# Full-height low weights, streamed constants in the wide attention stage, and state tables loaded one stage earlier

**Profiler page.** The page is one execution under the profiler, slowest core; times in us unless marked ns, Lnnn a source line. Parts: engine busy times, 40 slices in busy tenths (PEclk is TensorE's granted clock), DMA queues, the critical chain, the costliest instruction groups (busy, mean ns, idle before and its releaser), DMA issues. The chain is left out here.

```text
span 2395.8 us, 27044 instructions
## 1 busy us (share of the span) xinstructions
PE 1797.4 (75%) x8652; PEld 1357.0 (57%) x8652; DVE 1111.6 (46%) x2614; ACT 659.4 (28%) x1144; POOL 579.7 (24%) x514
## 2 busy tenths in 40 slices
PE   5886487758992399999368989887268889349994
PEld 3554365448991267777237575666245566237773
DVE  1124234455443478878346455473633444461113
ACT  0111122115661443332043425341011222003331
POOL 0002435322440000000002202021145576313330
PEclk9557698877995599999768888995578888559997
DMA  3001310011112200000100000000022332201112
GB/s 68 0 0 11 111 36 8 8 35 54 55 48 83 76 9 1 1 1 1 51 1 1 0 0 0 0 0 3 21 72 92 118 118 70 31 9 35 38 37 79
DMA packets 82506, 82.79 MB, mean 35 GB/s; under 512 B 38272, under 2 KB 62550, under 8 KB 82167
## 3 DMA queue, kind: packets, MB, share of 16 engines
q1 hardware_dynamic: 73724, 65.38, 9.7%
q0 software_dynamic: 6912, 15.34, 2.2%
q10 hardware_dynamic: 1787, 1.02, 0.2%
HBM read 69.97 MB, written 11.75 MB: 34 GB/s over the span
## 5 line engine op out<-in xcount | busy, mean ns | idle before, releaser
L145 POOL TENSOR_TENSOR norm_rstd<-norm_var_eps,minus_half 114x4 f32<-114x4 f32 x34 | 36.5, 1075 | 701.5 <-DVE norm_var_eps L133 701.1
L534 POOL TENSOR_TENSOR kblock<-qkT,c_mask 128x228 f32<-128x228 f32 (+1 forms) x128 | 108.3, 880 | 346.7 <-DVE qkT L2420 238.4
L617 DVE TENSOR_REDUCE negmax<-psum 114x6 f32<-114x684 f32 x96 | 83.5, 870 | 142.5 <-PE psum L558 142.5
L576 PE MATMUL psum<-vals,probsT 114*114 114x17 f32 (+1 forms) x1152 | 126.7, 253 | 10.8 <-ACT probsT L608 10.8
L576 PEld LDWEIGHTS psum<-vals,probsT 114*114 114x114 f32 x1152 | 124.1, 181 | 18.9 <-issue 9.0
L599 ACT ACTIVATE probs<-probs 114x684 f32<-114x684 f32 x96 | 74.0, 771 | 205.6 <-DVE probs L621 205.6
L2075 DVE TENSOR_TENSOR_SCAN state<-decay,drive 128x456 f32<-128x456 f32 x96 | 105.5, 1098 | 11.2 <-ACT decay L1978 11.1
L558 PE MATMUL psum<-kblock,qkT 128*114 128x228 f32 (+2 forms) x384 | 100.7, 409 | 9.9 <-POOL kblock L534 5.0
L543 PE MATMUL psum<-c_ident 128*114 128x384 f32 x256 | 97.6, 504 | 0.0
L1880 PE MATMUL psum<-product,c_ident 128*128 128x456 f32 x192 | 89.7, 550 | 0.6 <-DVE product L2084 0.6
L568 PE MATMUL psum<-c_ident,probs 114*114 114x114 f32 x576 | 74.4, 266 | 19.6 <-ACT probs L599 11.8
(11 more groups left out here) (493 smaller groups left out, 4565.5 us busy)
## 6 DMA issues: line engine op xcount, KB each, us to landing
mix_staged<-i_w_dram SPq DMA_DIRECT2D x32, 288.0 KB, 2.9
plane_raw<-b_w_dram SPq DMA_DIRECT2D x16, 384.0 KB
mix_staged<-i_w_dram SPq DMA_DIRECT2D x16, 384.0 KB, 5.3
back<-rows_out SPq DMA_DIRECT2D x16, 342.0 KB
plane_raw<-b_w_dram SPq DMA_DIRECT2D x8, 576.0 KB
mixed<-i_w_dram SPq DMA_DIRECT2D x16, 288.0 KB
mixed<-i_w_dram SPq DMA_DIRECT2D x8, 384.0 KB
mix_staged<-i_w_dram SPq DMA_DIRECT2D x16, 192.0 KB, 3.2
```

Source lines behind the costliest of these rows:

```text
L534: ins = pool.tensor_tensor(att.kblock[:, b, c, :, :], kT[:, c, cols(b)].unsqueeze(1).to_broadcast(shape), att.mask[:, :].unsqueeze(2).to_b ...
L576: mm = pe.matmul(att.context(u)[:, n, :], att.probsT[:, u % 2, n, :], att.vals[:, u // 2, u % 2 * UNIT_HEADS + n, :], start=True, stop=True)
L617: v.tensor_reduce(att.negmax[:, u % 2, :].rearrange("t (a n) -> t a n", a=2), att.pair(2 * (u % 2)), AX.X, ALU.max, negate=True)
```

**Starting point.**

- median of 3 runs: 2407.44 us (2399.41 to 2416.61)
- profiled execution, its span: 2397.6 us, 2395.8 us
- busy: PE, PEld, DVE, ACT, POOL: 75%, 57%, 46%, 28%, 24% of the span
- wide stage, first to last matmul: about 62 to 190 us
- its waits of PE, all four turns: for x_rest (L237), for probs (L404), for probsT (L409): 10.0, 9.5, 3.2 us
- gated and rotary stages: about 1200 to 1610 us, 1750 to 2030 us
- matmuls of 64 rows at L241: gated, rotary, wide: 48, 32, 16
- matmuls of 64 rows at L250: gated, rotary, wide: 48, 16, 16

**Computes.**

```python
h = _L0_tok_ref(x, ...)                       # patches to tokens
h = jnp.concatenate([h, txt], axis=1)         # 16 x 114 x 192
h = h + _L0_attn_ref(_layernorm(h), W_qkv, b_qkv)   # "wide" attention: one head of 192
h = h + _L0_ffn_ref(_layernorm(h), ...)       # 12 heads of 16, then 8 experts, 2 per token
h = h + _L1_attn_ref(_layernorm(h), ...)      # state-space scan, 16 states
h = h + _L1_ffn_ref(_layernorm(h), ...)       # gated heads of 64
h = h + _L2_attn_ref(_layernorm(h), ...)      # attention from positions
h = h + _L2_ffn_ref(_layernorm(h), ...)       # int8 product
h = h + _L3_attn_ref(_layernorm(h), ...)      # rotary heads of 16
h = h + _L3_ffn_ref(_layernorm(h), ...)       # 8 mixed experts, 2 per token
```

**Patch.**

1. The low weights of the last 64 channels stand in 128 partitions, like the high ones, and the fifth matmul of each product takes 128 rows of them against the whole `x.rest`.
2. The wide stage streams constants through TensorE at three places of each turn: three matmuls of 384 columns after the transposes of the tokens, three after the scores, one after the transposes of the probabilities.
3. The 96 transfers of the state tables are issued in the wide stage and no longer in the first heads stage.

```diff
--- before.py
+++ after.py
@@ -196,8 +196,7 @@
     def __init__(self, sb, name, columns):
         self.raw = sb(f"{name}_raw", [128, 2, columns])
         self.hi = sb(f"{name}_hi", [128, 2, columns], F32R)
-        self.lo = sb(f"{name}_lo", [128, columns], F32R)
-        self.lo_rest = sb(f"{name}_lo_rest", [REST, columns], F32R)
+        self.lo = sb(f"{name}_lo", [128, 2, columns], F32R)
 
     def load(self, sp, source, loaded):
 
@@ -210,9 +209,7 @@
         return act.activation(self.hi[:, :, :], self.raw[:, :, :], ACT.Copy)
 
     def low(self, v):
-        v.tensor_tensor(self.lo[:, :], self.raw[:, 0, :], self.hi[:, 0, :].bitcast(F32), ALU.subtract)
-        return v.tensor_tensor(self.lo_rest[:, :], self.raw[0:REST, 1, :], self.hi[0:REST, 1, :].bitcast(F32),
-                               ALU.subtract)
+        return v.tensor_tensor(self.lo[:, :, :], self.raw[:, :, :], self.hi[:, :, :].bitcast(F32), ALU.subtract)
 
 
 class SplitColumns:
@@ -236,18 +233,18 @@
 
     pe.matmul(out, w.hi[:, 0, m], x.hi[:, :], start=True, stop=False)
     pe.matmul(out, w.hi[:, 0, m], x.lo[:, :], start=False, stop=False)
-    pe.matmul(out, w.lo[:, m], x.hi[:, :], start=False, stop=False)
+    pe.matmul(out, w.lo[:, 0, m], x.hi[:, :], start=False, stop=False)
     pe.matmul(out, w.hi[:, 1, m], x.rest[:, :], start=False, stop=False)
-    return pe.matmul(out, w.lo_rest[:, m], x.rest[0:REST, :], start=False, stop=True)
+    return pe.matmul(out, w.lo[:, 1, m], x.rest[:, :], start=False, stop=True)
 
 
 def product_by_rows(pe, out, x, t, w, m, more=False):
 
     pe.matmul(out, x.hi[:, t], w.hi[:, 0, m], start=True, stop=False)
-    pe.matmul(out, x.hi[:, t], w.lo[:, m], start=False, stop=False)
+    pe.matmul(out, x.hi[:, t], w.lo[:, 0, m], start=False, stop=False)
     pe.matmul(out, x.lo[:, t], w.hi[:, 0, m], start=False, stop=False)
     pe.matmul(out, x.rest[:, t], w.hi[:, 1, m], start=False, stop=False)
-    return pe.matmul(out, x.rest[0:REST, t], w.lo_rest[:, m], start=False, stop=not more)
+    return pe.matmul(out, x.rest[:, t], w.lo[:, 1, m], start=False, stop=not more)
 
 
 
@@ -354,7 +351,7 @@
         total = sb("total", [T, GROUP])
         inv = sb("inv", [T, GROUP])
         w_loaded, w_high, w_split = (load_sem(n) for n in ("w_loaded", "w_high", "w_split"))
-        bias_scaled = load_sem("bias_scaled")
+        bias_scaled, tables_loaded = load_sem("bias_scaled"), load_sem("tables_loaded")
         names = ("xn_ready", "xT_psum", "xT_high", "xT_split", "qk_psum", "qk_ready", "v_psum", "v_ready", "scores_psum",
                  "max_ready", "probs_ready", "probsT_psum", "probsT_ready", "context_psum", "h_done")
         s = {n: sem(n) for n in names}
@@ -366,6 +363,8 @@
                 w.load(sp, a["a_wqkv"], w_loaded)
                 sp.dma_start(bqk[:, :], a["a_bqk"]).then_inc(w_loaded, 16)
                 sp.dma_start(bv[:, :], a["a_bv"]).then_inc(w_loaded, 16)
+                tables_sent = load_state_tables(sp, a, core.state_tables, tables_loaded)
+                sp.wait_ge(tables_loaded, 16 * tables_sent)
 
             @block.gpsimd
             def _(pool):
@@ -383,6 +382,7 @@
                     pe.wait_ge(s["xn_ready"], turn(i))
                     transpose_for_experts(pe, core, bank[0:2], xn, s["xT_psum"])
                     pe.wait_ge(s["h_done"], turn(i, 0))
+                    stream_constants(pe, core, bank[4][0:T, 0:384], 3)
                     pe.wait_ge(s["xT_split"], turn(i))
                     for j in range(4):
                         mm = product_by_columns(pe, bank[2 + j][0:C, 0:N], w, slice(j * C, (j + 1) * C), xT)
@@ -399,10 +399,12 @@
                             mm = pe.matmul(bank[0][0:T, cols(b)], qkT[:, c, cols(b)], qkT[:, 2 + c, cols(b)],
                                            start=(c == 0), stop=(c == 1))
                     mm.then_inc(s["scores_psum"], 1)
+                    stream_constants(pe, core, bank[4][0:T, 0:384], 3)
                     pe.wait_ge(s["probs_ready"], turn(i))
                     for b in range(GROUP):
                         mm = pe.transpose(bank[1][0:T, cols(b)], probs[:, b, :], core.ident[0:T, 0:T])
                     mm.then_inc(s["probsT_psum"], 1)
+                    stream_constants(pe, core, bank[4][0:T, 0:384], 1)
                     pe.wait_ge(s["v_ready"], turn(i))
                     pe.wait_ge(s["probsT_ready"], turn(i))
                     for b in range(GROUP):
@@ -732,7 +734,6 @@
         att = Heads(core, sb, sem, 16, core.mask16)
         router = Router(sb, sem, "router")
         w_loaded, ones_ready = load_sem("w_loaded"), load_sem("ones_ready")
-        tables_loaded = load_sem("tables_loaded")
         names = ("xnn_ready", "xT_psum", "xT_ready", "q_psum", "k_psum", "v_psum", "q_ready", "k_ready", "v_ready",
                  "oT_psum", "oT_ready", "out_psum", "zn_ready", "zn_kept", "zT_psum", "zT_ready", "logits_psum",
                  "logits_read", "gates_done")
@@ -748,7 +749,6 @@
                 sp.dma_start(w_router[0:REST, 1, :], a["b_wrouter"][HIGH:D, :]).then_inc(w_loaded, 16)
                 sp.dma_start(affine[:, :], a["b_affine"]).then_inc(w_loaded, 16)
                 sp.dma_start(routing.affine[:, :], a["b_affine2"]).then_inc(w_loaded, 16)
-                tables_sent = load_state_tables(sp, a, core.state_tables, tables_loaded)
                 for e in range(EARLY):
                     planes.load(sp, a, e)
                 with sp.Fori(0, TURNS) as i:
@@ -757,7 +757,6 @@
                     sp.dma_start(kept[:, :, 0:D], zn[:, :, :]).then_inc(s["zn_kept"], 16)
                     sp.dma_start(kept[:, :, D:WIDE_ROW], zn[:, :, HIGH:D]).then_inc(s["zn_kept"], 16)
                 sp.wait_ge(s["zn_kept"], TURNS * 32 + START)
-                sp.wait_ge(tables_loaded, 16 * tables_sent)
 
             @block.gpsimd
             def _(pool):
```

**Effect.** Change in run time: -4.1%.

The kernel after took 2309.49 us (median of 4 runs, 2298.18 to 2313.07), against 2407.64 us before, 98 us less: a ratio of 0.9585, interval 0.9553 to 0.9618. The profiled execution took 2310.39 us with a span of 2308.5 us, 87.3 us less than the span before.

The account below looks back on a forecast made before the run. TensorE was taken to set the wide stage's pace, almost wholly at the lower clock. Savings of 30 + 29 + 6 + 20 = 85 us off 2407 gave about 2325 us, range 2292 to 2362.

Parts of the forecast that it names:

- the wide stage's clock comes from the streams: Wide stage: streams fill its two longest waits per turn and bring 2.4 GHz for most work; up to 45 us, 30 taken.
- the tables free the expert weights: First heads stage: tables issued in the wide stage delay nobody, GpSimd splits experts early, TensorE's 31.14 us idleness goes; 29 us.
- 6 more by the clock of the next turn: First heads stage: the next turn's products no longer run at the lower clock; 6 us.
- the 64-row matmuls cost their products extra time: 96 column and 80 row products in three stages: about 0.25 us extra each, up to 44 us, 20 taken.
- The strongest way to a slower time: Clock stays low, streams outlast waits by 13 us, later stages lose 20, early weight splitting eats the 29: 2420 us.

**Why the prediction was right, and which of its terms were not.**

The prediction was 2325 us, between 2292 and 2362; the kernel took 2309.49 us, 98 us less than before, where 85 were forecast (2407 less 85 is 2322, written as about 2325). The direction and the three places held. The order did not: the forecast put the tables first (35 us), the streams second (30) and the 64-row matmuls last (20); made alone, the three parts gave 22, 21 and 57 us.

**The main cause.** Half of the saved time lies in the wide stage, which fell from 145.3 to 101.3 us in the profiled executions (44.0 of 87.3 us), and most of that is TensorE's clock: granted 0.54 before, 0.86 after, with the streamed products added and yet 24.5 us less of busy time. Two parts of the change bring it, and overlap. Full-height low weights alone brought the stage to 115.0 us at 0.67, the streamed constants alone to 116.4 us at 0.79; the whole change gave 44.0 us, not the sum of 59.2.

**Step: the wide stage's clock comes from the streams, worth 30 us.** The streams alone gave the 28.9 us that it counted. As an account of the whole stage the step missed: it left out what the matmuls of 64 rows did to the clock. In each column product (five matmuls of 456 columns, the fifth of 64 rows) the row of starts broke around the fifth: 0.51, 0.62 and 0.49 us between starts instead of 0.38. With these breaks the clock came late or not at all. In eight turns of two kernels with the old products and no streams, it rose inside the column products in five, 8.3 to 8.8 us after their start; in the first turn before the change TensorE was recorded busy without a pause for 20 us and was granted 0.50 all along. With full height alone the starts ran on unbroken, and 2.4 GHz came in every turn, 3.6 to 4.9 us into the products.

What breaks the row of starts is the change of height and not the 64 rows: four 64-row matmuls placed together took 0.99 us in all, the change back included. With the four of each turn's column products placed so, behind the sixteen of full height, the wide stage took 123.2 us at a granted 0.64, and the clock rose 4.3 us into the first turn's products. It had risen there before the first 64-row matmul started, so the runs do not say whether the breaks or the half-height work delayed the clock before. Of the 30.3 us of full height alone, about 10 are, by estimate, the spared breaks themselves (16 column products at 0.49 us, 16 row products at the 0.17 us by which their period fell at 2.4 GHz, 1.35 to 1.18 us), which leaves 20 for the clock.

The Trainium skill, page "TensorEngine Tiling (Array Packing)", section "Key Properties", says that changing the tiling mode, not merely the tile, drains TensorE. If a 64-row matmul between full ones is such a change, which no trace here shows by itself, the breaks of 0.51 and 0.62 us agree with it. The page "TensorE: Matmul & The Clock Gate" of the Trainium skill, section "What's actually happening", says that the default state is throttled and that activity releases the throttle. The trace agrees: the clock rose only behind a run of matmuls. It adds that a stretch which the profile shows as wholly busy was released much later, or not at all, while every fifth matmul had 64 rows.

**Step: the tables free the expert weights, 29 us, and 6 more by the clock of the next turn.** The mechanism held: with the tables alone moved, SyncE sent the expert weights at once, GpSimd split them right behind its previous work, and TensorE's wait before the router's transposes fell from 31.14 to 6.54 us. The size was too large twice. Every later turn of that stage has a wait of 6.5 us at this place, which belongs to the norm and stays, so 24.6 us were there to be had and the stage lost 24.4. And the next turn's column products took 9.62 us with the tables alone, against 9.29 before; with the whole change they took 8.36 us, but that turn as a whole took 75.1 us against 74.6. They begin at the lower clock with the long wait ahead of them or without it, so the 6 us were nothing.

**Step: the 64-row matmuls cost their products extra time, 0.25 us each, of which 20 us are saved over three stages.** The right mechanism, too small a figure: the forecast read 0.10 us of later start and 0.10 us of longer run off the rows and took 0.25 us. In the gated stage the period of a column product fell from 2.19 to 1.80 us, 0.39 us, as the matmul behind the 64-row one had been held up as well. The gated and rotary stages lost 11.5 and 14.2 us, 25.7 together, without the wide stage's share. 48 products at 0.39 us would be 18.7 us in the gated stage alone, but the granted clock there was 0.82 after and 0.84 before. Between two kernels that were both granted 0.85 in it, one with the old products and one with the new, the stage fell by 22.7 us (457.1 to 434.4).

**Why the sum came out near.** The wide stage gave 14 us more than its term, the heads stage 11 less, the 64-row matmuls 6 more, and 6.3 us were lost in stages that the change does not touch. That makes the 87.3 us between the two profiled executions; the 98 us of the medians are more because the profiled execution before was 10 us below its median. Errors of opposite sign met here, so that the sum came near the forecast is in part luck. Each part alone gave, by medians, 57 us (full height), 21 us (streams) and 22 us (tables): 100 together, against 98 measured. This agreement is chance too: in the wide stage the first two overlap by 15 us, and in the profiled execution of each of them the first heads stage was 12 us longer than before. That full height is by far the largest of the three was not foreseen.

**The strongest way to a slower time** in the forecast had the clock stay low and the streams outlast their waits by 3.3 us a turn. The clock rose, and the streams fitted: TensorE's waits of every turn fell from 22.7 us to 2.5, and in the second turn the products began 0.06 us after their input was ready (86.91 and 86.97).

**Still open.** Code that no part of the change touches shifted by up to 14 us between profiled executions (the first heads stage took 334.2 us before and 346.2 and 345.9 us in two kernels with the same code, the rotary stage 320.8 and 334.7). In the heads stage it is the clock, which fell in mid-turn in two of them. What decides between the two patterns was not tried. Nor is it known why the clock missed the first turn of the wide stage before the change (granted 0.50) and rose in the same matmuls of the kernel with only the tables moved, 8.8 us after their start. Stage differences of this size from one profiled execution are therefore uncertain, the 11.5 and 14.2 us above among them: with the old products the gated stage took 457.1 to 464.0 us in four executions and the rotary stage 317.1 to 334.7, with the new ones 434.4 to 450.2 and 306.6 to 309.7 in three.

**What to carry to other kernels.**

Look for matmuls of another height between full ones, and count what they do to the starts of their neighbours; where padding the operand to full height, or placing the short ones together, is free, it can pay more in clock than in starts (here about 20 us against 10, by the estimate above). Fill waits with constants where a stretch of dense work follows: here the first stream of a turn brought 9.6 of the 13.7 us that all three added to the saving of the wide stage. And from a wait that a change removes, subtract first what the same wait is in the turns where its cause is absent.

**What the runs showed of the hardware.**

- A matmul of 64 rows among matmuls of 128 rows cost its neighbours 0.49 us a product at 1.2 GHz (2.39 against 1.90 us) and 0.34 us at 2.4 GHz (1.38 us with the streams alone, 1.04 us after); four of them in a row took 0.99 us at 2.4 GHz, the change back included, where four full starts 0.21 us apart would take 0.84, and the first of them started 0.30 us behind the matmul before it.
- TensorE, busy for 20 us by every record, stayed at 1.2 GHz in one turn in which every fifth matmul had 64 rows. In five of eight such turns it came to 2.4 GHz 8.3 to 8.8 us after the start of the products; with 128 rows throughout it did so in all four turns, after 3.6 to 4.9 us.
- At 2.4 GHz the same 64-row matmuls did not bring the clock down: with the streams alone, four column products ran through at the full clock (67.45 to 73.11).
- The same code settled in one of two patterns of the clock, 75 or 78.5 us a turn, and kept it through the stage (the first heads stage in the profiled executions, five kernels with 75 us and two with 78.5).
